# First attention of a two-layer tower: small per-unit work moved from VectorE to GpSimd, and the maxima's transpose put four reductions later

**Profiler page.** One profiled execution on the slowest core, in us unless ns is written; L12 is line 12 of the kernel. 1 busy time (PEld: TensorE's weight loads), 2 busy tenths in 40 slices (PEclk: granted clock), 3 DMA queues, 4 the chain that ended last, 5 costly groups with the idle time before them and its releaser, 6 DMA issues.

```text
span 921.1 us, 16537 instructions
## 1 busy us (share of the span) xinstructions
PE 789.0 (86%) x6059; PEld 446.5 (48%) x6059; DVE 686.0 (74%) x2229; ACT 454.0 (49%) x890; POOL 164.8 (18%) x168
## 2 busy tenths in 40 slices
PE   5787988989999999999999849939428969899997
PEld 4553443333343333333334749936425655775553
DVE  6896479979999999999970554423999999452665
ACT  1474521868887888788788206712212224133000
POOL 6844020000000000000100060062130343213000
PEclk9999965989999999999999959978756567779999
DMA  3520215511111111111102013110000000100000
GB/s 115 127 32 1 53 38 91 198 39 27 24 24 24 23 24 24 23 24 25 25 17 96 1 47 83 36 48 13 2 0 2 1 2 1 47 1 0 12 12 23
DMA packets 29856, 32.42 MB, mean 35 GB/s; under 512 B 9216, under 2 KB 23312, under 8 KB 28816
## 3 DMA queue, kind: packets, MB, share of 16 engines
q1 hardware_dynamic: 28240, 28.22, 12.2%
q0 software_dynamic: 1536, 3.15, 1.2%
HBM read 16.74 MB, written 5.37 MB: 24 GB/s over the span
## 4 chain that ended last, share of the span: by engine, by line
PE 59%; DVE 25%; POOL 5%; DMA 3%; issue 3%; ACT 3%; SPq 2%; DVEq 0%; ACTq 0%; POOLq 0%
PE banks L1590 14%; PE banks L1577 12%; PE banks L1952 6%; PE banks L1476 6%; DVE s_mq L975 3%; DVE s_normed L1272 3%; DVE s_normed L1278 3%; PE banks L1720 2%; PE banks L1729 2%; PE banks L1492 2%; PE banks L1366 2%; DVE s_w_rwkv L1267 2%; DVE s_w_rwkv L1275 2%; DVE s_w_rwkv L1281 2%; POOL s_vals L480 2%
## 5 line engine op out<-in xcount | busy, mean ns | idle before, releaser
L975 DVE TENSOR_REDUCE s_mq<-banks 128x1 f32<-128x512 f32 x512 | 314.0, 681 | 17.0 <-PE banks L1476 15.6
L707 ACT ACTIVATE s_probs<-banks 128x512 f32<-128x512 f32 x344 | 186.4, 596 | 65.0 <-PE banks L1577 48.6
L1476 PE MATMUL banks<-s_kstack,s_qmax 64*128 64x512 f32 x512 | 202.1, 483 | 13.5 <-DVE s_mq L975 10.0
L1577 PE MATMUL banks<-s_qexp,s_kstack 64*128 64x512 f32 x512 | 189.3, 460 | 2.0 <-DMA s_qexp<-slots_out 2.0
L1577 PEld LDWEIGHTS banks<-s_qexp,s_kstack 64*128 64x128 f32 x512 | 78.3, 189 | 108.4 <-ACT s_probs L707 59.7
L1590 PE MATMUL banks<-s_probs,s_vals 128*32 128x256 f32 x1376 | 112.4, 399 | 1.6 <-ACT s_scratch L683 0.4
L707 ACT ACTIVATE s_scratch<-banks 128x512 f32<-128x512 f32 x168 | 91.2, 596 | 18.4 <-PE banks L1577 10.3
L1476 PEld LDWEIGHTS banks<-s_kstack,s_qmax 64*128 64x128 f32 x512 | 83.5, 197 | 33.3 <-DVE s_mq L975 26.4
L1492 PE MATMUL banks<-s_ident 128*128 128x128 f32 x434 | 64.4, 313 | 36.0 <-DMA s_vals<-slots_out,s_slot 13.4
L1492 PEld LDWEIGHTS banks<-s_ident 128*128 128x128 f32 x434 | 61.8, 227 | 39.7 <-issue 25.8
L1366 PE MATMUL banks<-s_ident,s_scratch 128*128 128x128 f32 x160 | 31.1, 347 | 44.7 <-POOL s_scratch L505 27.2
(11 more groups left out here) (287 smaller groups left out, 1225.5 us busy)
## 6 DMA issues: line engine op xcount, KB each, us to landing
s_scratch<-in_moe_w SPq DMA_DIRECT2D x2, 2048.0 KB, 10.2
slots_in<-in_zrow SPq DMA_DIRECT2D x16, 92.0 KB
slots_out<-s_scratch SPq DMA_DIRECT2D x11, 128.0 KB, 1.8
s_scratch<-in_pe SPq DMA_DIRECT2D x1, 1024.0 KB, 4.8
s_kstack<-s_fill SPq DMA_DIRECT2D x2, 512.0 KB, 9.3
s_qmax<-s_qhi SPq DMA_DIRECT2D x16, 64.0 KB, 1.9
s_qmax<-s_qlo SPq DMA_DIRECT2D x32, 32.0 KB, 2.0
s_qmax<-s_qhi SPq DMA_DIRECT2D x32, 32.0 KB, 2.0
```

Of the source, the lines that this page charges most:

```text
L707: act.activation(prob(m)[:, h, :], ring(score_slot(u, k, h)), ACT.Exp, scale=HD ** -0.5).then_inc(s["ring_out"], 1)
L975: dve.tensor_reduce(mq[:, 2 * t + h, kq:kq + 1], mbank(m), AX.X, ALU.max).then_inc(s["mxr_done"], 1)
L1476: pe.matmul(mbank(m), QM[u % 2][head_rows(h), t * P:(t + 1) * P], KST[head_rows(h), u % PAIRS, kq * CT:(kq + 1) * CT], start=True, stop=Tr ...
L1577: pe.matmul(ring(r), KST[head_rows(h), u % PAIRS, k * P:(k + 1) * P], QE[u % 2][head_rows(h), :], start=True, stop=True, tile_position=(64 ...
```

**Starting point.**

| what | value |
|---|---|
| median of 3 runs | 921.88 us (921.49 to 923.06) |
| profiled execution: its time, its span | 922.84 us, 921.1 us |
| TensorE, VectorE, ScalarE, GpSimd busy over the span | 86%, 74%, 49%, 18% |
| 200 to 230 us: TensorE, VectorE, ScalarE, GpSimd busy | 29.73, 29.21, 26.11, 0.00 us; granted clock 1.00 |
| 281 to 303 us: the same | 20.99, 20.75, 17.86, 0.00 of 22 us; granted clock 0.94 |
| one step of the unit on TensorE with nothing in its way (L1590 starts in the chain at 285.54 and 286.77 us) | 1.23 us |
| transpose of the head sums (L1614 in the chain) | 0.37 us |
| L1044 transpose of maxima, mean | 211 ns |
| L421 GpSimd power of 128x4, mean | 1038 ns |
| L412 GpSimd power of 128x8, mean | 1677 ns |
| L408 GpSimd tensor_scalar of 128x4, mean | 311 ns |
| L441 GpSimd tensor_scalar of 128x128 | 971 ns |
| TensorE's weight loads of L1476 waiting for VectorE, 215 to 495 us | 10.4 us, 11 times, longest 1.6 |

**Reference program.**

```python
h = layer_norm(x, ln1_g, ln1_b)
q, k, v = (h @ W + b for the three projections)     # 8 heads of 16, T = 2048
s = (q @ k.T) / 4                                   # per head, full T x T
o = softmax(s) @ v                                  # exp(s - max) @ v / sum
y = x + o @ Wo + bo
h = layer_norm(y)                                   # feeds the experts
```

**Change tried.** Per unit, GpSimd now makes the high and low parts of the maxima (a copy and a subtraction) and divides the head sums (a power of -1 and a multiplication); VectorE keeps the negated maximum and the transpose, which stands four reductions of the following unit later. The maxima have two buffers. For three of the four chunks GpSimd also makes the normalised rows; statistics stay on VectorE. The last unit's division and the last chunk stay there too.

```diff
@@ -117,7 +117,8 @@
         VN = sb("negmean", [P, 2, TPC])
         FILL = sb("fill", [P, 2, P])
         NB = sb("nbias", [P, 4, TILES])
-        mq = sb("mq", [P, 8, 4])
+        mq = sb("mq", [P, 2, 8, 4])
+        mone = sb("minusone", [P, 8])
         nm = sb("nm", [P, 8])
         cw = sb("cw", [P, TILES, E0])
         gt = [sb(f"gt{i}", [P, TILES, E0]) for i in range(4)]
@@ -160,7 +161,7 @@
             x0b_ready xh2_ready t2_done h2T_ready mix2_ready cr_done ck_done gelu_ready tc_ready vv2_done
             q_ready t3_done h1_ready xh3_ready t4_done x1T_ready q_done kk_done vt_done qhi_ready
             khi_ready qlo_ready klo_ready vals_ready stack_set kpair0_in xb_ready mxp_done
-            mxr_done nm_ready mx_out st_done av_done xev_ready dsum_done on_ready
+            mxr_done max_ready am_ready nm_ready mx_out st_done av_done xev_ready dsum_done on_ready
             wo_done y_ready xh4_ready t5_done tT_ready gl_done cw_ready cT_done cT_ready acc0_done
             acc0_ready w1_done hid_ready w2_done acc_ready h2_ready xh5_ready t6_done x2T_ready xm_ready xs_done
             gm_done gq_ready gb_done bt_ready qk_done qk_ready v1_done v1_ready s_done ns_ready
@@ -421,6 +422,7 @@
                     pool.tensor_tensor(RA[k][:, tl(c)], ve[:, 0, :], nh[:, 0:TPC], ALU.pow).then_inc(s["ln_rstd"], 1)
 
             step(pool.memset(nh[:, :], -0.5))
+            step(pool.memset(mone[:, :], -1.0))
             pool.wait_ge(s["w_idx"], 16)
 
             def halved_bias(c):
@@ -461,13 +463,47 @@
                 pool.wait_ge(s["xh3_ready"], c + 1)
                 pool.wait_ge(s["t4_done"], c + 1)
                 pool.tensor_tensor(X[:, tl(c), :], X[:, tl(c), :], rows_over("bof", TPC), ALU.add).then_inc(s["xb_ready"], 1)
-            for c in range(CHUNKS):
-                if c < CHUNKS - 1:
-                    pool.wait_ge(s["ring_out"], projected_slot(c) + 1)
-                    pool.wait_ge(s["xb_ready"], c + 1)
-                    pool.tensor_tensor(tokv(4)[:, tl(c), :], tokv(4)[:, tl(c), :], X[:, tl(c), :],
-                                       ALU.add).then_inc(s["y_ready"], 1)
-                rstd(3, c)
+            def negated(u):
+                pool.wait_ge(s["max_ready"], u)
+                pool.wait_ge(s["nm_ready"], u)
+                nmv = nm[:, :].rearrange("p (t h) -> p h t", h=2)
+                hi, lo = AM[:, 0, :, 0, :], AM[:, 0, :, 1, :]
+                step(pool.tensor_copy(hi, nmv))
+                pool.tensor_tensor(lo, nmv, hi.bitcast(f32), ALU.subtract).then_inc(s["am_ready"], 1)
+
+            def normalize(u):
+                pool.wait_ge(s["ring_out"], dsum_slot(u) + 1)
+                o = DS.rearrange("p (t h e) -> p t h e", t=TPC, h=2)
+                den = oden[:, 0, 0:2 * TPC].rearrange("p (t h) -> p t h", h=2)
+                step(pool.tensor_tensor(den, o[:, :, :, HD], mone[:, :].rearrange("p (t h) -> p t h", h=2), ALU.pow))
+                j = u % PAIRS
+                pool.tensor_tensor(tokv(6)[:, 0:TPC, 2 * j * HD:2 * (j + 1) * HD].rearrange("p t (h d) -> p t h d", h=2),
+                                   o[:, :, :, 0:HD], den.unsqueeze(3).to_broadcast([P, TPC, 2, HD]),
+                                   ALU.mult).then_inc(s["on_ready"], 1)
+
+            def residual2(c):
+                pool.wait_ge(s["ring_out"], projected_slot(c) + 1)
+                pool.wait_ge(s["xb_ready"], c + 1)
+                pool.tensor_tensor(tokv(4)[:, tl(c), :], tokv(4)[:, tl(c), :], X[:, tl(c), :],
+                                   ALU.add).then_inc(s["y_ready"], 1)
+
+            def normed3(c):
+                pool.wait_ge(s["ln_rstd"], 3 * CHUNKS + c + 1)
+                for t in range(c * TPC, (c + 1) * TPC):
+                    ins = pool.tensor_scalar(X[:, t, :], tokv(4)[:, t, :], MV[3][:, t, 0:1], RA[3][:, t:t + 1], ALU.subtract, ALU.mult)
+                ins.then_inc(s["xh4_ready"], 1)
+
+            for u in range(UNITS):
+                if u >= 1:
+                    normalize(u - 1)
+                if u + 1 < UNITS:
+                    negated(u + 1)
+                if u >= PAIRS and u % PAIRS == 1:
+                    rstd(3, u // PAIRS - 1)
+                    normed3(u // PAIRS - 1)
+                if u >= PAIRS and u % PAIRS == 0:
+                    residual2(u // PAIRS - 1)
+            rstd(3, CHUNKS - 1)
 
             pool.wait_ge(s["xs_zero"], 16 * UNITS)
             pool.wait_ge(s["slot_ready"], 1)
@@ -972,7 +1008,7 @@
                         m = u * 32 + 2 * i + h
                         dve.wait_ge(s["mxp_done"], m + 1)
                         kq, t = divmod(i, TPC)
-                        dve.tensor_reduce(mq[:, 2 * t + h, kq:kq + 1], mbank(m), AX.X,
+                        dve.tensor_reduce(mq[:, u % 2, 2 * t + h, kq:kq + 1], mbank(m), AX.X,
                                           ALU.max).then_inc(s["mxr_done"], 1)
 
 
@@ -1032,15 +1068,19 @@
 
             ON = tokv(6)
 
-            def negated(u):
-                dve.wait_ge(s["mxr_done"], 32 * (u + 1))
-                step(dve.tensor_reduce(nm[:, :], mq[:, :, :], AX.X, ALU.max, negate=True))
-                if u >= 2:
-                    dve.wait_ge(s["mx_out"], 16 * (u - 1))
+            def negated():
+                dve.wait_ge(s["mxr_done"], 32)
+                step(dve.tensor_reduce(nm[:, :], mq[:, 0, :, :], AX.X, ALU.max, negate=True))
                 nmv = nm[:, :].rearrange("p (t h) -> p h t", h=2)
                 hi, lo = AM[:, 0, :, 0, :], AM[:, 0, :, 1, :]
                 step(dve.tensor_copy(hi, nmv))
                 step(dve.tensor_tensor(lo, nmv, hi.bitcast(f32), ALU.subtract))
+
+            def turned(u):
+                if u >= 1:
+                    dve.wait_ge(s["am_ready"], u)
+                if u >= 2:
+                    dve.wait_ge(s["mx_out"], 16 * (u - 1))
                 dve.transpose(AMT[:, u % 2, :].bitcast(f32), AM[:, :, :, :, :].rearrange("p z h l t -> p (z h l t)").bitcast(f32)).then_inc(s["nm_ready"], 1)
 
             def normalize(u):
@@ -1067,21 +1107,23 @@
                 dve.wait_ge(s["ln_rstd"], 3 * CHUNKS + q + 1)
                 normed(3, q, X, tokv(4), RA[3], s["xh4_ready"])
 
-            negated(0)
+            negated()
+            turned(0)
             maxes(1, 0, AHEAD)
             for u in range(UNITS):
                 more = u + 1 < UNITS
                 if more:
                     maxes(u + 1, AHEAD, 16)
-                    negated(u + 1)
-                if u >= 1:
-                    normalize(u - 1)
+                    dve.wait_ge(s["mxr_done"], 32 * (u + 2))
+                    dve.tensor_reduce(nm[:, :], mq[:, (u + 1) % 2, :, :], AX.X, ALU.max, negate=True).then_inc(s["max_ready"], 1)
+                if u + 2 < UNITS:
+                    maxes(u + 2, 0, 2)
+                if more:
+                    turned(u + 1)
                 if u >= PAIRS and u % PAIRS == 1:
                     stats3(u // PAIRS - 1)
-                if u >= PAIRS and u % PAIRS == 2:
-                    normed3(u // PAIRS - 1)
                 if u + 2 < UNITS:
-                    maxes(u + 2, 0, AHEAD)
+                    maxes(u + 2, 2, AHEAD)
             normalize(UNITS - 1)
             projected(CHUNKS - 1)
             stats3(CHUNKS - 1)
```

**Estimate beforehand.** TensorE and VectorE, both nearly full, were taken to bound the attention in turns, VectorE's gaps stalling TensorE. Savings of 3.6, 4.2 and 7.5 us summed to 15 of 921.9 us; predicted 907 us, from 903 to 914.

**Effect.** Run time went down by 1.2%.

The changed kernel takes 909.09 us (906.01 to 909.42, four runs) against 921.68 us (920.17 to 923.06, four runs); the ratio is 0.9879 with a 95% interval of 0.9842 to 0.9916. The profiled executions took 922.84 and 908.99 us, with spans of 921.1 and 907.2 us.

A forecast was written before the change was run, and what follows sets the result against it.

The forecast's parts named there:

- take turns: Attention: TensorE (20.3 us a unit) and VectorE, both nearly full, alternately set the pace; VectorE's reading pauses stall TensorE.
- The sum: Attention units: nine plain save 3.6 us, three with normalised rows 4.2, three with statistics 7.5; 15 us of 921.9.
- The last term: Three attention units with statistics: about 2.5 us saved each, stall and lost clock together, 7.5 us.
- to fit the banks mostly: Attention units with statistics: the remaining VectorE gap of some 1.4 us should mostly be covered by TensorE's four banks.
- The two others: Attention: nine plain units save 0.4 us each (3.6), three with normalised rows 1.4 each (4.2).
- The clock: Attention units with statistics, 23.40 us before: granted clock falls to 0.94 over 22 us after the stall.
- The way to the other side: Attention transpose: VectorE waits for slow GpSimd, 0.5 us in 15 units beyond savings, about 925 us; slower had chance 0.03.
- 2.3 had been forecast: Attention, transpose of the maxima: comes about 2.3 us later, with some 5 us between maxima landing and next unit's start.

**Why the prediction was right.**

The main cause: between two stretches of reductions VectorE left TensorE's four banks unread for 1.17 us in a plain unit of the attention and 2.36 us in one with statistics, and TensorE stood still for all but about 0.65 us of it. The change shortens these gaps to 0.22 us (in two pieces) and 1.39 us. A plain unit went from 20.77 to 20.25 us, one with normalised rows from 21.79 to 20.25, one with statistics from 23.41 to 20.89. Over the attention that is 14.3 us. The two profiled spans differ by 13.9 us and the medians by 12.6 (921.68 and 909.09 us); 907 us was forecast, with 903 to 914 as the range. Single runs of one kernel lie some microseconds apart (19 more of the old one from 916.25 to 924.95 us), so the units, which repeat to 0.05 us, say more than the medians.

**What bounds the attention.** The forecast was that TensorE and VectorE take turns, with TensorE's own need at 20.3 us a unit. Measured: 20.25 us, and it stays there when VectorE is given two extra multiplications per unit (0.38 us more of gap). With four (0.78 us more) a plain unit takes 20.54 us. A unit with statistics, whose gaps are already over the limit, gets longer by the full 0.42 us with two. So about 0.65 us of gap is free and nothing more. TensorE's waits are waits for VectorE to free a bank, but the number of banks was four in every kernel, so that it is what sets the 0.65 us was not tested. Units with the output projection follow this only in part: the change takes 0.52 us off them as off a plain unit, yet four extra multiplications add only 0.04 us, and the cause of that is open.

**VectorE's load is not its gap.** Adding up VectorE's work in the old kernel gives 19.2 us of reductions and 1.17 us of other work, 20.4 us, hardly more than TensorE's 20.25, yet the unit took 20.77. VectorE can't work ahead. Where it has caught up it waits for TensorE's matmuls and then starts a reduction every 0.62 us, against 0.60 behind a gap; from the timeline of VectorE in the old kernel:

```profile
229.19 4.38 DVE L975 TENSOR_REDUCE s_mq<-banks 128x1 f32<-128x512 f32 x7 [0.16 <-PE banks L1476]
```

So time that it has free earlier in the unit doesn't count towards the gap.

**The sum.** The forecast was nine plain units at 0.4 us, three with normalised rows at 1.4, and three with statistics at 2.5, stall and clock together: 15 us. The last term was right, 7.6 us measured, though the gap of 1.39 us that stays in these units was to fit the banks mostly, and it still costs 0.64 us in each. The two others had the wrong counts: there are seven plain units of 0.52 us (3.6 us, the sum as forecast, by two errors that cancel) and two with rows of 1.53 us (3.1 instead of 4.2). The third unit with normalised rows has no maxima of a following unit to read, so VectorE could stop there at no cost, and it takes 19.16 us in both kernels. The step that failed is the count of gaps that anyone waits for; that the total came near has some luck in it.

**The clock.** The forecast put part of the units with statistics down to the clock falling after the stall. In the old kernel two steps behind the stall took 2.16 and 1.68 us instead of 1.23; their eight value products took 1.01 us, and 0.57 in the steps after. From 265 to 285 us the granted clock averaged 0.91, and in the new one 1.00. The Trainium skill, "TensorE: Matmul & The Clock Gate", in the section on what is actually happening, has the clock at two levels, 1.2 and 2.4 GHz, set by how busy the engine has been; this trace agrees, with a granted clock of 0.50 from 280.5 to 283.5 us, right behind the stall, and of 1.00 from 284.5 us on; the products were 1.77 times as long at the lower level. With all the work left on VectorE, but the gap cut in two by four reductions, the units with statistics fell from 23.41 to 21.88 us at full clock, while plain ones stayed at 20.7. So of the 7.6 us some 4 to 4.5 were clock and the rest stall.

**What the pieces are worth.** With the division alone on GpSimd the kernel took 913.86 us, and the attention was 9.6 us shorter: 0.42 us in each plain unit, 0.41 in each with normalised rows, and 1.9 in each with statistics, where the clock no longer fell. With the normalised rows put back on VectorE it took 909.92 us, 1.2 us more in the attention: the rows are the small term.

**The way to the other side.** The rival forecast had VectorE waiting at the transpose for GpSimd's high and low parts, 0.5 us in each unit, and about 925 us. With the four reductions taken out from in front of the transpose exactly that wait appears, 0.57 us a unit, and it costs 0.2 us in a plain unit and 0.74 in one with statistics. The kernel takes 914.28 us, so even then it is faster than before. The forecast's own sum for this case does not come out: 0.5 us in each of 15 units on top of 921.9 us is 929 us and not 925. With the reductions in place VectorE waits for GpSimd once, for 0.6 us, behind the last maxima. The transpose now stands 1.9 us later behind the last reduction than before (2.3 had been forecast), and that delays nothing: TensorE never waits for the maxima's transfer in the units between 200 and 480 us.

**GpSimd as a neighbour.** Its power takes 1.65 us for 128x8 values where VectorE's reciprocal took 0.16, its multiplication 0.40 us against 0.29, its four normalised rows 3.16 us against 1.11; TensorE never waits for any of it between 200 and 480 us. One of VectorE's reductions of maxima takes 681 ns on average in the new kernel and 681 ns in the old one, where GpSimd stood idle for most of the attention; nine that ran beside GpSimd's normalised rows, from 280.2 to 284.9 us, took 676 ns each. The Trainium skill, "SBUF — State Buffer", in the section on who interferes with whom, says that on trn2 a `tensor_reduce` never contends with GpSimd; these numbers agree.

**What to carry to other kernels.**

Where one engine reads banks that another fills, measure the consumer's gaps, not its load. Here a gap was free up to about 0.65 us and cost one for one beyond, and an engine that follows its producer cannot save up for it. Two long gaps four instructions apart added up, since the consumer gained only hundredths of a microsecond per instruction on its producer; cutting one gap in two helped the clock and hardly the stall. Slow work on an idle engine is worth it if the hand-over back is filled with the consumer's own next work, and gaps behind which no one waits should not be counted.

**What was not expected of the hardware.**

The granted clock fell behind one stop and not behind another that was nearly as long. In the old kernel TensorE stood still for 1.18 us in a unit with statistics and the clock fell from 2.4 to 1.2 GHz, three times out of three; it stood still for 1.04 us in a unit with normalised rows and the clock held, in two of two. From the timelines of TensorE before, statistics first:

```profile
279.89 0.58 PE L1476 MATMUL banks<-s_kstack,s_qmax 64*128 64x512 f32 x1 [1.18 <-DVE s_mq L975]
...
303.16 0.50 PE L1476 MATMUL banks<-s_kstack,s_qmax 64*128 64x512 f32 x1 [1.04 <-DVE s_mq L975]
```

In the changed kernel with the transpose put back directly behind the last reduction, TensorE stood still for 0.87 us at the statistics and the clock held there too. With only the division taken off VectorE the gap at the statistics was 0.44 us shorter than in the old kernel, the clock held, and the unit was 1.9 us shorter. What makes the clock fall behind one stop and not behind the other was not isolated: the lengths of the stops differ, and so does the work around them.
